# A graph network with a mixture of experts: one-hot operands interleaved by two, nodes kept a step later, and a reordered preparation

## The chip, the cores and the metric

One core of a Trainium2 chip runs the whole program. The metric is the device time of one execution in microseconds (us). Engines in the profile: PE is TensorE (PEld its weight loads), DVE is VectorE, ACT is ScalarE, POOL is GpSimd, SP is SyncE, which here only issues transfers.

## The reference

6250 nodes of 256 features, 200000 edges sorted by target, then a block of four experts whose gates come from an attention over 131072 other edges. Cut to what matters:

```
x = x + gnn(layernorm(x), W, b, (src, dst))
    # xt = xn @ W.T + b;  out[d] = sum over edges (s -> d) of xt[s];  out / (degree + 1)
x = x + ffn(layernorm(x)[None], ..., edge_index)
    # h = x @ W_gat; attention over edges, softmax per target; layernorm; top 2 of 4;
    # experts: gelu(x @ W1[e] + b1[e]) @ W2[e] + b2[e], weighted by the gates
```

## The kernel before

Nodes lie in 49 tiles of 128. The work has four stages, one after another: the preparation, the message-passing loop, the attention levels, the experts. The change touches the first two.

**Preparation** (0 to 169 us). The edges are loaded 1664 to a row into 121 partitions. VectorE packs them (source, target and a tag in one number), takes every 32nd target as a sample and writes two one-hots of it, `hlo` and `hhi`; 52 matmuls of TensorE (L881) count them into a histogram. From it come, through the small steps `running_sums`, `row_counts`, `most_passes` and `step_table` of VectorE and `starts`, `turn_counts` and `sum_steps` of TensorE, the rows at which each tile's edges begin and the number of passes per tile (`info`, announced by `idx_ready`). In the same time each tile of x goes through the layer norm and W: `row_stats` and `coefficients` on VectorE per batch of 7 tiles, ScalarE writes `xs`, TensorE transposes it (`turn_row`, L906) and multiplies it with W (`through_W`, two fp32 matmuls of 256 columns, four entries of L914), ScalarE writes the high half of the result in fp16 (`high`) and VectorE the low half (`low`, L1212). Behind each tile's `low`, `pieces_of(t)` lets VectorE do a piece of other work: the steps above, and the sorting of the attention's edges (`push_back`, `order_back`), with the count of the fullest partition (`count_back`) and `unpack_edges` at its end. The pieces are spread over tiles 1 to 38. The scale `wsc` of the halves needs the maximum of |W| over all partitions, a `partition_all_reduce` of GpSimd (L615); another one gives the largest fill (L617). After the tiles VectorE zeroes a half of the count matrix C (L1306) and copies the turned lo rows (L1314), which SP stores. GpSimd waits for these before it enters the loop.

**The loop** runs 50 steps, one tile of targets and up to 64 edge rows each. A step has 16 blocks (`SCN`), numbered k. For a block VectorE writes one-hots of four edge columns (`one_hots`): `Sl` (L1338, the low part of the source, 4 x 128) and `OHC` (L1340, 4 x 98). Both lie with the column index innermost, so that the compared value has a unit step of four in the inner dimension; TensorE reads either with a step of four elements. It multiplies them (`build`, L951, four matmuls of 98 columns) into one of two PSUM banks, ScalarE copies the counts to C (`evacuate`, L746), and TensorE multiplies C of the step before with the rows of x (`dense`, L959 and L960, six matmuls per block with weights loaded for each). The one-hots have a ring of four buffers: VectorE waits for `built` of four blocks before (L1337), TensorE for `oh_ready`. At fixed k of the step VectorE finishes the node tile of the step before (`ready_node`: degrees, means, `add_mean`, `add_bias`, moments, `normalise` at k = 13), with ScalarE's square root (`deviation`) between; TensorE transposes the result (`turn_xn`, L974) and multiplies it by W_gat (`h_product`, L981), ScalarE copies both out (`keep_xT`, `keep_h`), and GpSimd stores them (`keep`) and fetches the edge rows of the next step (`fetch`, an indirect DMA, L638); TensorE turns these (`turn_edges`, L968) and VectorE takes the keys from them (`take_keys`). All orders are written out by hand; each engine works its list in order.

## Time and profile before

| | us |
|---|---|
| median of 3 runs | 2793.38 (2790.39 to 2793.63) |
| the profiled execution | 2787.8 |
| its span in the trace | 2785.8 |
| preparation, to the first build | 0 to 169.3 |
| loop, 50 steps, to its last block | 169.3 to 1036.5 |
| attention and experts | 1036.5 to 2785.8 |

The median is 0.2% above the profiled execution. A line of the page or of a view names the source line, the engine, the operation, out<-in by the program's names, and shapes; `x4` merges four instructions, whose length runs from the first start to the last end. What stands in brackets is the idle time of the engine ahead of the instruction and what ended it. Matmuls overlap, and their ends are modelled: two lines of TensorE are compared by their starts.

### The profile page before, as it was taken

The numbers are of one execution on the slowest core, as the hardware profiler recorded it, in microseconds if no ns is written. First come the engines' busy times: TensorE is split into PE (matmuls) and PEld (weight loads), VectorE is DVE, ScalarE is ACT, GpSimd is POOL, SyncE is SP. The second block draws the span as 40 slices with busy tenths as digits, with TensorE's granted clock in tenths as the row PEclk, the third lists the DMA queues.
The fourth block names the chain that finished last, engine by engine and source line by source line (L and its number), as shares of the span: only waits on it lengthen the run. The fifth ranks groups of instructions, "written<-read, shape, count | busy, mean of one in ns | idle before, by whom it ended". The sixth has DMA issues, their size and how long they took to land. (4 is left out here: it accounts for less than half of the span.)

```text
span 2785.8 us, 77477 instructions
## 1 busy us (share of the span) xinstructions
PE 2447.3 (88%) x26176; PEld 2076.6 (75%) x26176; DVE 2175.0 (78%) x6940; ACT 1660.6 (60%) x2310; POOL 1067.4 (38%) x1388
## 2 busy tenths in 40 slices
PE   3769999999999993888888888888888759999999
PEld 2559999999999992777777777777777636666666
DVE  6868888888888875888888888888888775556556
ACT  2534444444444444777777777777777645555554
POOL 0012222222222213777777777777777400000000
PEclk9889999999999995999999999999999979999999
DMA  5300000000000004211211211111111120000000
GB/s 148 133 10 24 24 24 24 24 24 24 24 24 25 24 27 127 36 33 35 35 32 36 36 32 36 35 33 36 32 36 32 21 68 15 15 8 15 14 9 17
DMA packets 112470, 97.61 MB, mean 35 GB/s; under 512 B 41851, under 2 KB 96027, under 8 KB 112315
## 3 DMA queue, kind: packets, MB, share of 16 engines
q1 hardware_dynamic: 83675, 85.14, 10.3%
q0 software_dynamic: 28768, 12.15, 4.4%
q8 instruction: 13, 0.21, 0.0%
q14 instruction: 14, 0.11, 0.0%
HBM read 79.84 MB, written 23.76 MB: 37 GB/s over the span
## 5 line engine op out<-in xcount | busy, mean ns | idle before, releaser
L685 POOL DMA_INDIRECT rows<-att_table,istage x848 | 846.1, 998 | 282.7 <-issue 282.4
L1027 PE MATMUL PS<-M,S 128*128 128x260 f16 x6784 | 792.0, 277 | 165.0 <-DVE M L1558 165.0
L1027 PEld LDWEIGHTS PS<-M,S 128*128 128x128 f16 x6784 | 658.0, 98 | 279.9 <-issue 173.0
L746 ACT CAST C<-PS 128x392 f16<-128x392 f32 x800 | 402.7, 503 | 463.4 <-PE PS L951 463.4
L959 PE MATMUL PS<-XR,C 128*128 128x257 f16 x2499 | 603.6, 278 | 0.0
L960 PE MATMUL PS<-XR,C 128*128 128x256 f16 x2499 | 590.1, 272 | 0.0
L798 ACT ACTIVATE ST<-lob,minus_node 128x1024 f16<-128x1024 f16 x432 | 460.0, 1135 | 4.2 <-DMA lob<-lo_rows 4.2
L951 PE MATMUL PS<-OHC,Sl 128*128 128x98 f16 x3200 | 421.0, 266 | 2.2 <-DVE OHC L1340 2.2
L803 ACT ACTIVATE ST<-ST 128x4096 f16<-128x4096 f16 x108 | 390.7, 3617 | 0.1
L1338 DVE TENSOR_TENSOR Sl<-iota_four,low 128x512 f16<-128x512 f16 x800 | 337.1, 421 | 30.9 <-DVE xnb L1387 11.5
L951 PEld LDWEIGHTS PS<-OHC,Sl 128*128 128x128 f16 x3200 | 312.6, 115 | 13.4 <-issue 2.5
L1512 DVE TENSOR_SCALAR S<-iota_lo,estage 128x512 f16<-128x512 f16 x848 | 299.2, 363 | 0.0
L1340 DVE TENSOR_TENSOR OHC<-iota_key,key 128x392 f16<-128x392 f16 x800 | 284.7, 356 | 0.0
L1072 PE MATMUL PS<-AG,W1h 128*128 (+1 forms) x1248 | 267.0, 370 | 17.4 <-DVEq L1657 14.8
L959 PEld LDWEIGHTS PS<-XR,C 128*128 128x128 f16 x2499 | 259.2, 104 | 23.8
L960 PEld LDWEIGHTS PS<-XR,C 128*128 128x128 f16 x2499 | 254.6, 102 | 21.9
L858 ACT ACTIVATE hh<-PS,b1T,esc 128x512 f32<-128x512 f32 (+1 forms) x208 | 155.4, 753 | 193.0 <-PE PS L1072 184.1
L1669 DVE SCALAR_TENSOR_TENSOR hh<-hh,esc 128x512 f16<-128x512 f32 (+1 forms) x208 | 145.3, 720 | 153.4 <-ACT hh L862 153.1
L1084 PE MATMUL PS<-W2h,hh 128*128 128x256 f16 x2352 | 263.2, 272 | 1.5 <-DVE hh L1669 1.5
L1084 PEld LDWEIGHTS PS<-W2h,hh 128*128 128x128 f16 x2352 | 229.7, 98 | 36.6 <-issue 1.9
L1558 DVE TENSOR_TENSOR M<-vh,Hm 128x2080 f16<-128x2080 f16 x212 | 253.8, 1239 | 3.6
L1072 PEld LDWEIGHTS PS<-AG,W1h 128*128 128x128 f16 x1248 | 116.6, 97 | 153.9 <-issue 19.3
(309 smaller groups left out, 2410.0 us busy)
## 6 DMA issues: line engine op xcount, KB each, us to landing
lob<-lo_rows SPq DMA_DIRECT2D x108, 256.0 KB
rows<-att_table,istage POOLq DMA_INDIRECT x848
xin<-x_pad SPq DMA_DIRECT2D x50, 128.0 KB, 2.0
x_next<-xnew SPq DMA_DIRECT2D x50, 128.0 KB, 1.7
XR<-x_next SPq DMA_DIRECT2D x7, 896.0 KB, 11.2
x_pad<-in_x_dram SPq DMA_DIRECT2D x1, 6250.0 KB
out_dram<-XR SPq DMA_DIRECT2D x12, 512.0 KB
W_see<-in_L_ffn_W_dram SPq DMA_DIRECT2D x100, 56.0 KB, 1.8
```

The source lines that it names most:

```text
L685: pool.indirect_dma_start(rows[:, h, k, :], None, atable, bass.IndirectOffsetOnAxis(ap=istage[:, h * BC + k:h * BC + k + 1], axis=0)).then ...
L746: nc.scalar.copy(C[:, h, :, k * CPS * WN:(k + 1) * CPS * WN].rearrange("p a (w r) -> p w a r", r=WN), PS[:, k % 2, 0:CPS * KW].rearrange(" ...
L798: last = nc.scalar.activation(ST[:, h, j, :], lob[:, h, :], ACT.Abs, bias=minus_node[:, j:j + 1])
L803: nc.scalar.activation(flat_st, flat_st, ACT.Relu, bias=1.0, scale=-1.0).then_inc(turned_kept, 1)
L951: last = nc.tensor.matmul(PS[:, k % 2, w * KW:(w + 1) * KW], Sl[:, k % RING, :, w], OHC[:, k % RING, :, w], start=True, stop=True)
L959: nc.tensor.matmul(PS[:, PSY + h, 0:AGW], C[:, h, a, :], X16[:, a, D:2 * D + 1], start=(a == 0), stop=False, skip_group_check=True)
L960: last = nc.tensor.matmul(PS[:, PSY + h, 0:D], C[:, h, a, :], X16[:, a, 0:D], start=False, stop=(a == NHB - 1), skip_group_check=True)
L1027: last = nc.tensor.matmul(PS[:, j, 0:HIV], S[:, h, r, j * P:(j + 1) * P], M[:, h, r, part * HIV:(part + 1) * HIV], start=False, stop=False ...
L1072: last = nc.tensor.matmul(PS[:, c, 0:nt * P], W1h[:, wpart, a, e, c * P:(c + 1) * P], rhs, start=(a == 0 and wpart + xpart == 0), stop=(a ...
L1084: last = nc.tensor.matmul(o, hh[:, e % 2, hpart, c, t * P:(t + 1) * P], W2h[:, wpart, e, c, :], start=(c == 0 and hpart + wpart == 0), sto ...
L1338: vec.tensor_tensor(Sl[:, k % RING, :, :], iota_four[:, :, :], low16[:, k * CPS:(k + 1) * CPS].unsqueeze(1).to_broadcast([P, P, CPS]), ALU ...
L1512: return vec.tensor_scalar(S[:, h, r, :], iota_lo[:, :], estage[:, h, r:r + 1], None, ALU.is_equal)
```

## The change

1. `Sl` and `OHC` are laid out in pairs: [CPS // 2, 128, 2] and [CPS // 2, 98, 2], so that TensorE reads them with a step of two; the iotas they are compared with have two copies in place of four.
2. The bias b is added by a third matmul of `through_W` (one row of ones by `b_bc`). `add_bias` and the second instruction of `means` go, `FIN` is 9, and the scale takes the bias in.
3. `keep` handles a node one step later: `h_product` moves from block 14 to block 4 of the next step, `turn_xn` from 11 to 15, ScalarE's `keep_h` from 15 to 6, `deviation` from 9 to 10, `keep_xT` from 12 to 15. The tile numbers in `latch` get one more place.
4. The preparation: SP loads b and batch 0 of x ahead of the edges. VectorE's edge counting is cut into seven parts behind tiles 0 to 6; the pieces run to tile 46, the side jobs of TensorE stand at tiles 8, 11, 14, 17 and 44. The largest fill is found by a transposing matmul and a reduction in place of GpSimd's reduction. GpSimd zeroes the half of C. GpSimd enters its loop without waiting for the lo rows; `keep` waits for them.

```diff
-        OHC = sb("OHC", [P, RING, KW, CPS], F16, g1)
-        Sl = sb("Sl", [P, RING, P, CPS], F16, g1)
-        iota_four = sb("iota_four", [P, P, CPS], F16, g1)
-        iota_key = sb("iota_key", [P, KW, CPS], F16, g1)
+        OHC = sb("OHC", [P, RING, CPS // 2, KW, 2], F16, g1)
+        Sl = sb("Sl", [P, RING, CPS // 2, P, 2], F16, g1)
+        iota_two = sb("iota_two", [P, P, 2], F16, g1)
+        iota_key = sb("iota_key", [P, KW, 2], F16, g1)
...
+            sp.dma_start(b_bc[:, :], bcast(flat(b), D)).then_inc(w_in, 16)
+            sp.dma_start(xb[:, 0, 0:BT, :], x_t[:, 0:BT, :]).then_inc(xb_in[0], 16)
...
-                sp.dma_start(xb[:, b_ % 3, 0:full, :], x_t[:, b_ * BT:b_ * BT + full, :]).then_inc(xb_in[b_ % 3], 16)
+                if b_ > 0:
+                    sp.dma_start(xb[:, b_ % 3, 0:full, :], x_t[:, b_ * BT:b_ * BT + full, :]).then_inc(xb_in[b_ % 3], 16)
...
-                    sp.dma_start(b_bc[:, :], bcast(flat(b), D)).then_inc(small_loaded, 16)
...
-            pool.wait_ge(fill_ready, 1)
-            nc.gpsimd.partition_all_reduce(fill[:, 1:2], fill[:, 0:1], P, RED.max).then_inc(fill_reduced, 1)
+            pool.wait_ge(etab_stored, 16 * P // GRAIN)
+            pool.wait_ge(hist_done, 1)
+            nc.gpsimd.memset(C[:, 1, :, :].rearrange("p a n -> p (a n)").bitcast(F32), 0.0).then_inc(C_clear, 1)
...
-            def keep(n):
...
+            def keep(n, u=None):
...
+                pool.wait_ge(lo_stored, 32)
...
-                keeps.link(nc.gpsimd.tensor_copy(at[:, 0:D], flat_xT), nc.gpsimd.tensor_copy(latch[:, 0:1], latch[:, 1:2]))
+                shift = [nc.gpsimd.tensor_copy(at[:, 0:D], flat_xT), nc.gpsimd.tensor_copy(latch[:, 0:1], latch[:, 1:2])]
+                if u is not None:
+                    shift.append(nc.gpsimd.tensor_copy(latch[:, 4:5], tiles[:, ds(u, 1)]))
+                keeps.link(*shift)
...
+                return (nc.gpsimd.tensor_copy(H[:, ds(tile, 1), :].rearrange("p a n -> p (a n)"), hst[:, :]),
+                        nc.gpsimd.tensor_copy(latch[:, 2:3], latch[:, 3:4]))
...
-                keeps.link(nc.gpsimd.tensor_scalar(row_idx[:, :], row_at[:, :], float(ALLROWS), None, ALU.min))
+                keeps.link(nc.gpsimd.tensor_scalar(row_idx[:, :], row_at[:, :], float(ALLROWS), None, ALU.min),
+                           nc.gpsimd.tensor_copy(latch[:, 3:4], latch[:, 4:5]))
...
-            pool.wait_ge(etab_stored, 16 * P // GRAIN)
-            pool.wait_ge(ef_done, 2)
-            pool.wait_ge(lo_stored, 32)
...
-                        keeps.link(keep(q0 + p), nc.gpsimd.tensor_copy(latch[:, 2:3], tiles[:, ds(u, 1)]),
+                        keeps.link(*keep(q0 + p, u),
...
-                keeps.link(keep(Q))
+                keeps.link(*keep(Q))
...
-            for n in range(1, 3):
+            for n in range(1, 4):
...
-                    keeps.link(keep(Q + n))
+                    keeps.link(*keep(Q + n))
...
-                act.wait_ge(kept, n + 1)
-                act.wait_ge(h_done, n + 1)
+                act.wait_ge(kept, n + 2)
+                act.wait_ge(h_done, n + 2)
...
-                        if k == 9:
+                        if k == 6:
+                            keep_h(q)
+                        if k == 10:
...
-                        if k == 12:
+                        if k == 15:
...
-                        if k == 15:
-                            keep_h(q)
...
+                keep_h(Q + n)
...
-                keep_h(Q + n)
+            keep_h(Q + 2)
...
+            def turn_fill():
+                pe.wait_ge(fill_ready, 1)
+                nc.tensor.matmul(PS[0:1, 6, 0:P], fill[:, 0:1], identf[:, :], start=True, stop=True).then_inc(fill_reduced, 1)
...
-                    last = nc.tensor.matmul(PS[:, 2 + t % 4, 0:D], xTs[:, t % 2, a * P:(a + 1) * P], WT[:, a, :], start=(a == 0), stop=(a == 1))
+                    nc.tensor.matmul(PS[:, 2 + t % 4, 0:D], xTs[:, t % 2, a * P:(a + 1) * P], WT[:, a, :], start=(a == 0), stop=False)
+                last = nc.tensor.matmul(PS[:, 2 + t % 4, 0:D], ones_row[0:1, :], b_bc[0:1, :], start=False, stop=True)
...
-                for at, do in ((BT, starts), (2 * BT, turn_counts), (3 * BT, sum_steps)):
+                for at, do in ((8, count_hots), (11, starts), (14, turn_counts), (17, sum_steps), (44, turn_fill)):
...
-                    last = nc.tensor.matmul(PS[:, k % 2, w * KW:(w + 1) * KW], Sl[:, k % RING, :, w], OHC[:, k % RING, :, w], start=True, stop=True)
+                    last = nc.tensor.matmul(PS[:, k % 2, w * KW:(w + 1) * KW], Sl[:, k % RING, w // 2, :, w % 2], OHC[:, k % RING, w // 2, :, w % 2], start=True, stop=True)
...
-                        if k == 11:
-                            turn_xn(q)
+                        if k == 4:
+                            h_product(q)
...
-                        if k == 14:
-                            h_product(q)
+                        if k == 15:
+                            turn_xn(q)
...
-            v.wait_ge(w_in, 16)
...
+            v.wait_ge(w_in, 32)
...
+            def count_edges(part):
+                if part == 0:
+                    v.wait_ge(iotas_ready, 1)
+                    v.wait_ge(edges_loaded, 16 * 8)
+                    link(vec.tensor_scalar(dstn[nats, :], dstn[nats, :], FAR, None, ALU.min),
+                         vec.tensor_scalar(srcn[nats, :], srcn[nats, :], N - 1, None, ALU.min))
+                if part == 1:
+                    link(vec.tensor_tensor(turns_back[nats, :], dstn[nats, 0:EPR], dstn[nats, 1:EPR + 1], ALU.is_gt),
+                         vec.tensor_scalar(smp[nats, 0, :], ends_at, 7, None, ALU.arith_shift_right),
+                         vec.tensor_scalar(smp[nats, 1, :], ends_at, P - 1, None, ALU.bitwise_and))
+                if part == 2:
+                    link(vec.tensor_scalar(smp[nats, 1, :], smp[nats, 1, :], 1, None, ALU.arith_shift_right),
+                         vec.tensor_reduce(inv[nats, :], turns_back[nats, :], AX.X, ALU.max),
+                         vec.tensor_scalar(dstn[nats, :], dstn[nats, :], 13, None, ALU.logical_shift_left))
+                if part == 3:
+                    link(vec.tensor_tensor(srcn[nats, :], srcn[nats, :], dstn[nats, :], ALU.bitwise_or),
+                         vec.tensor_copy(smph[nats, :, :], smp[nats, :, :]))
+                if part == 4:
+                    link(vec.tensor_scalar(srcn[nats, :], srcn[nats, :], TAGGED, None, ALU.bitwise_or))
+                    v.sem_inc(rows_packed, 1)
+                if part == 5:
+                    link(vec.tensor_tensor(hlo[nats, :, :], iota_lo[nats, 0:CK].unsqueeze(1).to_broadcast([EROWS, SPR, CK]),
+                                           smph[nats, 1, :].unsqueeze(2).to_broadcast([EROWS, SPR, CK]), ALU.is_equal))
+                if part == 6:
+                    link(vec.tensor_tensor(hhi[nats, :, :], iota_lo[nats, 0:NT].unsqueeze(1).to_broadcast([EROWS, SPR, NT]),
+                                           smph[nats, 0, :].unsqueeze(2).to_broadcast([EROWS, SPR, NT]), ALU.is_equal))
+                    v.sem_inc(hots_ready, 1)
...
+            def most_back():
...
+                v.wait_ge(fill_reduced, 1)
+                link(vec.tensor_reduce(fill[0:1, 1:2], PS[0:1, 6, 0:P], AX.X, ALU.max))
+                link(vec.tensor_scalar(fill[0:1, 2:3], fill[0:1, 1:2], float(FRONT + 2 * BC - 1), None, ALU.add))
+                link(vec.tensor_copy(pairs_i[0:1, 0:1], fill[0:1, 2:3]))
+                link(vec.tensor_scalar(pairs_i[0:1, 1:2], pairs_i[0:1, 0:1], 4, None, ALU.arith_shift_right))
...
-                hops = {1: running_sums, 9: row_counts, 16: most_passes, 23: step_table}
+                hops = {10: running_sums, 13: row_counts, 16: most_passes, 19: step_table, 45: most_back}
+                stages = [(k, j) for k in range(1, 9) for j in range(k - 1, -1, -1)]
+                if t < 7:
+                    count_edges(t)
                 if t in hops:
                     hops[t]()
-                    return
-                if 2 <= t <= 4:
-                    pack_edges(t - 2)
-                if 5 <= t <= 15 and t != 9:
-                    push_back(t - 5 - (t > 9))
-                stages = [(k, j) for k in range(1, 9) for j in range(k - 1, -1, -1)]
-                if 17 <= t <= 35 and t != 23:
-                    first = 2 * (t - 17 - (t > 23))
-                    for k, j in stages[first:first + 2]:
-                        order_back(k, j)
-                if t == 36:
+                elif 7 <= t < 42:
+                    n = t - 7 - sum(1 for h in hops if h < t)
+                    if n < 3:
+                        pack_edges(n)
+                    elif n < 13:
+                        push_back(n - 3)
+                    else:
+                        for k, j in stages[2 * (n - 13):2 * (n - 13) + 2]:
+                            order_back(k, j)
+                elif t == 42:
                     count_back()
-                if t == 38:
+                elif t == 46:
                     unpack_edges()
 
-            assert NT > 38
+            assert NT > 46
...
+            row_scale()
...
-            v.wait_ge(etab_stored, 16 * P // GRAIN)
-            v.wait_ge(hist_done, 1)
-            link(vec.memset(C[:, 1, :, :], 0.0))
-            v.sem_inc(C_clear, 1)
-            v.wait_ge(fill_reduced, 1)
-            link(vec.tensor_scalar(fill[:, 2:3], fill[:, 1:2], float(FRONT + 2 * BC - 1), None, ALU.add))
-            link(vec.tensor_copy(pairs_i[:, 0:1], fill[:, 2:3]))
-            link(vec.tensor_scalar(pairs_i[:, 1:2], pairs_i[:, 0:1], 4, None, ALU.arith_shift_right))
...
-            v.wait_ge(small_loaded, 16 * 7)
+            v.wait_ge(small_loaded, 16 * 6)
...
-                vec.tensor_tensor(Sl[:, k % RING, :, :], iota_four[:, :, :],
-                                  low16[:, k * CPS:(k + 1) * CPS].unsqueeze(1).to_broadcast([P, P, CPS]), ALU.is_equal)
-                vec.tensor_tensor(OHC[:, k % RING, :, :], iota_key[:, :, :],
-                                  key16[:, k * CPS:(k + 1) * CPS].unsqueeze(1).to_broadcast([P, KW, CPS]), ALU.is_equal).then_inc(oh_ready, 1)
+                vec.tensor_tensor(Sl[:, k % RING, :, :, :], iota_two[:, :, :].unsqueeze(1).to_broadcast([P, CPS // 2, P, 2]),
+                                  low16[:, k * CPS:(k + 1) * CPS].rearrange("p (a b) -> p a b", b=2).unsqueeze(2).to_broadcast([P, CPS // 2, P, 2]), ALU.is_equal)
+                vec.tensor_tensor(OHC[:, k % RING, :, :, :], iota_key[:, :, :].unsqueeze(1).to_broadcast([P, CPS // 2, KW, 2]),
+                                  key16[:, k * CPS:(k + 1) * CPS].rearrange("p (a b) -> p a b", b=2).unsqueeze(2).to_broadcast([P, CPS // 2, KW, 2]), ALU.is_equal).then_inc(oh_ready, 1)
...
-                fin.link(vec.tensor_scalar(dgs[:, 2:3], dgs[:, 1:2], wsc[:, 3:4], None, ALU.mult),
-                         vec.tensor_tensor(dgs[:, 3:4], dgs[:, 1:2], acc_y[:, D:D + 1], ALU.mult))
+                fin.link(vec.tensor_scalar(dgs[:, 2:3], dgs[:, 1:2], wsc[:, 3:4], None, ALU.mult))
...
-            def add_bias():
-                fin.mark(vec.scalar_tensor_tensor(xnew[:, :], b_bc[:, :], dgs[:, 3:4], xnew[:, :], ALU.mult, ALU.add))
```

## Rows read from the trace of the kernel before

**Rows 1.** The view by windows: length, busy us (xinstructions) per engine, PE clock, DMA

```profile
41.60:132.00 90.40, 61.87 (x251) 44.05 (x250) 79.39 (x330) 48.40 (x123) 0.35 (x1) 0.85 0.36 121
132.00:144.60 12.60, 11.50 (x54) 9.03 (x54) 4.53 (x10) 9.60 (x24) 0.00 (x0) 0.86 0.01 3
...
169.30:1036.50 867.20, 867.20 (x8452) 811.77 (x8453) 726.65 (x2692) 428.79 (x950) 206.41 (x496) 1.00 0.08 23
```

**Rows 2.** The page of the profile, its first line.

```profile
span 2785.8 us, 77477 instructions
```

**Rows 3.** View by line, 169 to 1037: count, busy, mean ns, idle before

```profile
L951 PE MATMUL PS<-OHC,Sl 128*128 128x98 f16 x3200 | 421.0, 266 | 2.2 <-DVE OHC L1340 2.2
...
L1338 DVE TENSOR_TENSOR Sl<-iota_four,low 128x512 f16<-128x512 f16 x799 | 336.7, 421 | 30.9 <-DVE xnb L1387 11.5 <-DVE mv L1372 10.5 <-PE PS L951 0.9
```

**Rows 4.** Timeline of PE, 500 to 517: start, length (us), instruction

```profile
500.61 0.53 PE L951 MATMUL PS<-OHC,Sl 128*128 128x98 f16 x4
500.96 0.29 PE L959 MATMUL PS<-XR,C 128*128 128x257 f16 x1
...
501.63 0.53 PE L951 MATMUL PS<-OHC,Sl 128*128 128x98 f16 x4
...
515.65 0.53 PE L951 MATMUL PS<-OHC,Sl 128*128 128x98 f16 x4
```

**Rows 5.** Timeline of PE, 1500 to 1530, the attention's look-up

```profile
1500.08 1.76 PE L1017 MATMUL PS<-Tad,ST 128*128 128x52 f16 x64
```

**Rows 6.** Timeline of DVE, 500 to 520: parts of a step

```profile
503.65 0.15 DVE L1356 TENSOR_TENSOR dgs<-dgs,acc_y 128x1 f32<-128x1 f32 x1
503.93 0.43 DVE L1338 TENSOR_TENSOR Sl<-iota_four,low 128x512 f16<-128x512 f16 x1
...
505.55 0.48 DVE L1364 SCALAR_TENSOR_TENSOR xnew<-b_bc,dgs,xnew 128x256 f32<-128x256 f32 x1
505.95 0.42 DVE L1338 TENSOR_TENSOR Sl<-iota_four,low 128x512 f16<-128x512 f16 x1
...
511.88 0.36 DVE L1340 TENSOR_TENSOR OHC<-iota_key,key 128x392 f16<-128x392 f16 x1
...
515.42 0.43 DVE L1338 TENSOR_TENSOR Sl<-iota_four,low 128x512 f16<-128x512 f16 x1
...
516.04 0.42 DVE L1338 TENSOR_TENSOR Sl<-iota_four,low 128x512 f16<-128x512 f16 x1
```

**Rows 7.** View by line, 0 to 290: a constant inner operand

```profile
L1138 DVE TENSOR_TENSOR C<-iota_lo,smph 121x3328 f16<-121x3328 f16 x1 | 3.6, 3624 | 0.2 <-DVE C L1136 0.2
```

**Rows 8.** Timeline of DVE, 0 to 50 and 140 to 160

```profile
15.41 1.08 DVE L1125 TENSOR_SCALAR C<-C 121x1760 int32<-121x1760 int32 x1 [8.39 <-DMA C<-in_src_dram]
...
32.55 0.15 DVE L1188 TENSOR_SCALAR wsc<-wsc 128x1 f32<-128x1 f32 x1 [0.16 <-DVE hhi L1140]
...
41.62 0.48 DVE L1212 SCALAR_TENSOR_TENSOR XR<-PS,wsc,XR 128x256 f16<-128x256 f32 x1 [4.51 <-ACT XR L715]
...
144.09 0.48 DVE L1212 SCALAR_TENSOR_TENSOR XR<-PS,wsc,XR 128x256 f16<-128x256 f32 x1 [0.38 <-ACT XR L715]
...
152.62 0.06 DVE L1422 MEMSET fresh<- 128x1 f32 x1 [2.77 <-issue]
```

**Rows 9.** Timeline of POOL, 0 to 60 and 118 to 175

```profile
16.36 1.15 POOL L615 PARTITION_ALL_REDUCE wsc<-wsc  x1 [9.81 <-issue]
...
162.62 0.25 POOL L636 TENSOR_SCALAR row_idx<-row_at 64x1 int32<-64x1 f32 x1 [7.74 <-issue]
```

**Rows 10.** Timeline of PE, 0 to 60 and 130 to 175

```profile
48.08 0.44 PE L906 MATMUL PS<-identf,xs 128*128 128x128 f32 x2 [2.43 <-ACT xs L723]
...
54.28 0.69 PE L906 MATMUL PS<-identf,xs 128*128 128x128 f32 x2 [3.69 <-ACT xs L723]
...
136.72 1.04 PE L914 MATMUL PS<-WT,Sl 128*128 128x256 f32 x4
...
166.60 0.48 PE L968 MATMUL PS<-identf,eb 128*128 128x128 f32 x1 [16.17 <-DMA eb<-edge_rows,row_idx]
```

More of the change, by code:

```diff
@@ L1398, in ready_node @@
                     add_mean(n)
-                if k == 8:
-                    fin.catch()
-                    add_bias()
                 if k == 9:
@@ L1446, in _ @@
                         ready_node(Q + n, k)
-            v.wait_ge(kept, Q + 3)
+            v.wait_ge(kept, Q + 4)
             v.wait_ge(xstored, Q * 16 + 48)
```

67 lines of the change are left out of this document (27 added, 40 removed).

## The prediction

> **What bounds the kernel now.** I read the busy time by stage first. The message-passing loop (50 steps, 16 blocks each) takes 867.2 us, a third of the span; the preparation ahead of it takes 169.3 us [rows 1]. All that the diff touches lies in these two; what comes after (the attention levels and the experts) is only started earlier or later. The profiled execution took 2787.8 us, of which the span is 2785.8 [rows 2]; the three timed runs have a median of 2793.4, so I work out a difference and apply it to both.
>
> In the loop TensorE shows 867.20 busy of 867.20 at a granted clock of 1.00, VectorE 726.65 [rows 1]. Of TensorE one must not read the busy share but starts: matmuls overlap. A block is four build matmuls (L951, 98 columns) and six dense ones (256 or 257 columns). It starts at 500.61, its dense part at 500.96, the next block at 501.63 [rows 4]: 0.35 us for the build, 0.67 for the dense part, 1.02 in all. Sixteen blocks are 16.3; the mean step is 867.2 / 50 = 17.3, so about 1.0 goes to the transposes and the H product. The dense matmuls move 256 columns in 0.11 us, 2.3 columns per ns. At that pace 98 columns would take 0.042, but a build matmul takes 0.35 / 4 = 0.088. The look-up of the attention stage loads 128 weights and moves 52 columns in 1.76 / 64 = 0.028 [rows 5], both operands contiguous. So the build pays for something that is neither its columns nor a weight load as such: both its operands are read with a step of four elements.
>
> Then VectorE. Of 799 Sl instructions (L1338) the whole loop shows 0.9 us of waiting for TensorE's build, and TensorE's builds show 2.2 us of waiting for VectorE [rows 3]. Neither waits for the other: two engines with the same step. I followed VectorE through one step for this: a pair of one-hots takes 0.62 from start to start (515.42 to 516.04), and from the last OHC (511.88, plus 0.27 until the next instruction could start) to the first Sl of the next step (515.42) go 3.3 us of loop entry and key taking [rows 6]. Sixteen pairs are 9.9; what is left of 17.3, 4.1, is node work between them. As almost none of it is waiting for TensorE, VectorE is no engine with 16% to spare; its gaps are its own issue and its own chained waits. That is the reading on which the forecast turns.
>
> **Part 1: operands interleaved by two.** It halves the steps of both build operands. TensorE's bounds for a build matmul: 0.042 (its columns at the dense pace) and 0.088 (nothing changes). I take 0.045, since halving the step would halve 0.088 if the time goes with the length of memory passed over, and columns bound it there. Build 0.18, block 0.85, TensorE's step 17.3 - 16 x 0.17 = 14.6. The sum takes this 14.6 only to show that TensorE drops out as the bound.
>
> The Trainium skill ("SBUF — State Buffer", section "Door 1: The DMA port swizzle") speaks against this: an access pattern gets full bandwidth as long as two accesses fall in each 16-byte line, which fp16 at a step of four does already. By it the build would have nothing to gain; the sum would be that of rival (a), 2781; the 0.088 against 0.028 [rows 4, 5] speak against the rule.
>
> On VectorE the two one-hot instructions write as many elements as before (512 and 392), with an inner run of two in place of four. No row shows a run of two. Bounds: as now, 421 ns for 512 elements [rows 3], or element by element as L1138 does, where the compared value is constant along the inner run: 3328 in 3.62 us, 1.09 ns each [rows 7]. I take "as now": the inner run still has a unit step in all three operands, as L1338 has and L1138 has not.
>
> **Part 2: the bias goes through W.** Per step VectorE loses add_bias, 505.55 to 505.95, 0.40, and the second instruction of means (L1356): 503.65 to 503.93 is 0.28 with the wait behind it, of which about 0.07 goes, as the wait then follows L1355 [rows 6]. With 0.05 that VectorE spends on waiting for the standard deviation (my estimate, from pair starts that differ by so much from step to step), VectorE's own step is 17.3 - 0.05 - 0.47 = 16.8. TensorE at 14.6 no longer covers it: **VectorE sets the step, and the build's gain of 2.7 us per step is cut to 0.5**. 50 x 0.5 = **-25.5 us** (bounds -28 and, if TensorE stays at 17.3, 0).
>
> **Part 3: delayed keeping.** TensorE's H product moves to block 4 of the next step and its transposes to block 15, ScalarE's copies with them, GpSimd's keep one step later with one more 1-element copy per link. Nothing is added to the loop on TensorE or VectorE. VectorE's normalise waits for ScalarE's deviation, now behind block 10's evacuation; VectorE is at block 13 then and TensorE less than a block behind, which by my count leaves some 0.4 us. At cost nothing; if that cover is gone, at most the 0.5 of part 2. At the loop's end TensorE trails VectorE's last pair (511.88) by 3.4 us today (its block starts at 515.65) [rows 4, 6]; with TensorE waiting for pairs it trails by under 1: **-2.5**. The two nodes after the loop lose add_bias from a serial chain, and one more kept node waits for nothing that isn't there: **-1**.
>
> **Part 4: the start of the loop.** VectorE is ready for step 0 at 152.9 (L1422 at 152.62), but the first transposed edges come at 166.60, behind a GpSimd that begins its fetch at 162.62 after 7.74 us of issue [rows 8, 9, 10]. By the code GpSimd waits for the stored lo rows before its loop, and these follow VectorE's last copies, just ahead of 152.62. The diff puts this wait behind the fetch, into keep, and the end of the preparation no longer gates it: the 7.74 us pass while VectorE still works. What is queued behind the new wait is the fetch for step 1, needed in block 12 of step 0, some 13 us on. The transposes end at 167.1 [rows 10]; 167.1 - 152.9 = **-14.2**. The zeroing of C (2.7, with 0.6 of wait) leaves VectorE for a GpSimd idle there, and three small instructions move up into tile 45: **-3.3**.
>
> **Part 5: the rows before it.** VectorE's first row is at 41.62 [rows 8]. Edge counting stands ahead of it, 15.41 to 32.55, 17.1 us. Now x is loaded first; the scale is what holds the first row, and that needs GpSimd's reduction, 16.36 + 1.15 [rows 9], then 1.3 for scale and ScalarE: 18.8. That the scale now takes the bias in as well, one more load and two small instructions, is over before 16.36. The edges, behind x in SP's queue, may land 1 us later than 15.4 and aren't missed. From there: VectorE's busy time of 41.6 to 144.6, 79.4 + 4.5 = 83.9 [rows 1], plus 17.1, brings 119.8. Its gaps there are 11.0 before 132.0 and 8.1 after, where its pieces have run out [rows 1]. I keep 9 of the first. The last 8.1 shrink to 3, as pieces now reach tile 46. New gaps: TensorE's four side jobs now stand at tiles 8, 11, 14 and 17 and wait for VectorE's tiles 6, 10, 13 and 16, where before five or six tiles lay between. Each stop costs VectorE the job (0.2 to 3 us) and one row's products and evacuation, 3.5 on average: 14. The bias is a third matmul beside two of 256 columns in fp32 that take 1.04 [rows 10]: +0.5 per tile on TensorE, 24 us in all, of which VectorE's own 1.7 per tile hides most: 5. Sum: 119.8 + 9 + 3 + 14 + 5 = 150.8, against 144.6: **+6**. The bounds are wide: +16 if TensorE is at half clock at each stop, -4 if the stops cost half. The four edge stores wait for the packed rows, now at about 35, and x batch 3 behind them in SP's queue is needed at tile 15, about 70: hidden, with over 10 us to spare.
>
> **Sum:** -25.5 - 2.5 - 1 - 14.2 - 3.3 + 6 = -40.5. The profiled execution becomes 2747, the median 2753.
>
> **Rivals.**
> (a) TensorE stays the bound: the step of two costs the build as much as four did. The loop then keeps 17.3, and only parts 4 and 5 with 1 us of part 3 are left: -12.5, 2781. For it speaks that no row shows a step of two; against it that any gain over 0.5 us per step (8 ns per build matmul) already hands the bound to VectorE. This is also where the skill's line rule leads.
> (b) VectorE's one-hots fall to one element at a time: about 0.27 more for 512 elements and 0.20 for 392, 0.47 x 800 = +376 on the forecast: 3129. For it: VectorE would be the bound, so nothing hides it, and no row shows a run of two; against it: runs of four go at twice L1138's pace. It decides from 0.05 per pair, which by 800 gives back the whole gain of 40.5.
> (c) TensorE's clock falls inside the loop. With VectorE as the bound TensorE idles about 2.3 us once per step, at the wrap. In the preparation an idle time of 2.43 left a transpose pair at 0.44, one of 3.69 brought it to 0.69 [rows 10]: 2.3 is on the safe side. If it fell, the first four blocks would take 0.6 more each, 2.4 against 2.3 of slack: about nothing up to 0.5 per step, at worst 2778.
> (d) The preparation is 16 longer rather than 6: 2763.
>
> **How the numbers follow.** Forecast, with (d) in it: 0.68. (a) 0.16, (b) 0.06, (c) 0.05, other 0.05. The likeliest case's own range is 2738 to 2768. Adding (a) and (c) the range is 2736 to 2786; (b) and the rest stay out. 0.2%, about 5.6 us, is what a measurement of this kernel can tell from no change. Faster 0.86; same 0.05 (a with a preparation that gains nothing); slower 0.09 (b and others).
>
> **What would show it.** Right: TensorE waits for L1340 once per step; a build lasts about 0.18; pair starts still lie 0.62 apart; steps of 16.8; the first L968 no longer the last to come; first row near 19, last near 151. Wrong: a build still 0.35 (a), a pair over 0.65 (b), blocks of 1.6 after each wrap (c), or stops of over 5 us at tiles 8, 11, 14 and 17.

## The result, and the profile after

The changed kernel takes 2808.84 us (median of 5, 2805.71 to 2812.05) against 2792.14 for the one before: a ratio of 1.0069, 95% interval 1.0058 to 1.008. It is 17 us slower where 39 us faster were forecast. The profiled execution has a span of 2810.3 against 2785.8, 24.5 us more; the parts below are made against these two.

The page's first line and the view by windows of the kernel after (length, then busy us and instructions of PE, PEld, DVE, ACT, POOL, then PE clock, DMA share, GB/s); they answer to [rows 1, 2]:

```profile
span 2810.3 us, 77713 instructions
...
60.00:200.60 140.60, 135.15 (x322) 77.95 (x323) 67.80 (x285) 46.98 (x114) 1.85 (x4) 0.50 0.18 61
...
207.50:1058.00 850.50, 756.57 (x8451) 667.27 (x8452) 717.96 (x2591) 427.57 (x950) 241.73 (x602) 0.98 0.08 24
```

From 60.0 to 200.6 TensorE is busy 135 of 141 us at a granted clock of 0.50, the lower level of 1.2 GHz, and VectorE has work for half of the time. The rows of the preparation were bound by VectorE before and are bound by TensorE now. The timeline of PE shows a row among the first ones, the histogram's matmuls, a row at the upper level and then the stop after which the lower one stays:

```profile
20.56 0.69 PE L920 MATMUL PS<-identf,xs 128*128 128x128 f32 x2
...
24.03 0.69 PE L920 MATMUL PS<-identf,xs 128*128 128x128 f32 x2
...
42.45 2.97 PE L891 MATMUL PS<-hhi,C 121*64 121x49 f16 x52 [0.99 <-DVEq L1170]
...
48.50 0.44 PE L920 MATMUL PS<-identf,xs 128*128 128x128 f32 x2
...
50.36 0.44 PE L920 MATMUL PS<-identf,xs 128*128 128x128 f32 x2
...
60.59 0.45 PE L898 MATMUL PS<-hist,tri 64*64 64x49 f32 x2 [8.30 <-DVEq L1185]
...
61.61 0.69 PE L920 MATMUL PS<-identf,xs 128*128 128x128 f32 x2
62.09 1.91 PE L928 MATMUL PS<-WT,Sl 128*128 128x256 f32 x4
63.93 1.22 PE L929 MATMUL PS<-b_bc,ones_row 1*128 1x256 f32 x2
65.08 0.69 PE L920 MATMUL PS<-identf,xs 128*128 128x128 f32 x2
```

A row takes 50.36 - 48.50 = 1.86 us from start to start up there and 65.08 - 61.61 = 3.47 after the stop of 8.3. The first rows, from 17 us on and ahead of every new stop, take the same 3.47 (20.56 to 24.03), although the clock column reads 1.00 there. The upper level comes only behind the 52 matmuls of the histogram, which hold no matmul of the bias. In the kernel before, a stop of 3.69 us left the same fall behind it [rows 10], but its mean clock over the rows was 0.85 [rows 1]: there the clock came back each time. Here it does not, through 140 us in which TensorE hardly waits.

The timeline of DVE, for [rows 8] (first and last low half, the first one-hot):

```profile
18.17 0.48 DVE L1241 SCALAR_TENSOR_TENSOR XR<-PS,wsc,XR 128x256 f16<-128x256 f32 x1 [0.66 <-ACT XR L723]
...
200.10 0.48 DVE L1241 SCALAR_TENSOR_TENSOR XR<-PS,wsc,XR 128x256 f16<-128x256 f32 x1 [0.32 <-ACT XR L723]
...
206.67 0.42 DVE L1370 TENSOR_TENSOR Sl<-iota_two,low 128x512 f16<-128x512 f16 x1
```

With these and the same points of the kernel before (last low half 144.09, first Sl 168.46, last Sl 1030.94, first instruction behind the loop's nodes 1056.08), the time divides so:

| stretch | before | after | forecast | measured |
|---|---|---|---|---|
| start to last low half | 144.1 | 200.1 | +6 | +56.0 |
| to the first Sl | 24.4 | 6.6 | -17.5 | -17.8 |
| to the last Sl | 862.5 | 848.9 | -25.5 | -13.5 |
| to the end of the loop's nodes | 25.1 | 22.9 | -3.5 | -2.2 |
| the rest | 1729.7 | 1731.7 | 0 | +2.0 |
| sum | 2785.8 | 2810.3 | -40.5 | +24.5 |

The loop by line (as [rows 3]), and the wrap of one step (the change from its last block to the next step's first), PE first, then DVE, then POOL:

```profile
L1370 DVE TENSOR_TENSOR Sl<-iota_two,low 128x512 f16<-128x512 f16 x800 | 355.7, 445 | 30.4 <-DVE xnb L1415 11.2 <-PE PS L966 6.1 <-DVE mv L1400 5.0
...
L966 PE MATMUL PS<-OHC,Sl 128*128 128x98 f16 x3200 | 284.1, 211 | 97.0 <-DVE OHC L1372 96.8
```

```profile
549.89 0.36 PE L966 MATMUL PS<-OHC,Sl 128*128 128x98 f16 x4 [2.14 <-DVE OHC L1372]
550.09 0.27 PE L974 MATMUL PS<-XR,C 128*128 128x257 f16 x1
...
550.74 0.35 PE L966 MATMUL PS<-OHC,Sl 128*128 128x98 f16 x4
```

```profile
547.99 0.25 DVE L1363 TENSOR_SCALAR keyf<-kint,base_of 128x64 f32<-128x64 int32 x1 [0.24 <-DVE lowi L1361]
...
548.64 0.83 DVE L1370 TENSOR_TENSOR Sl<-iota_two,low 128x512 f16<-128x512 f16 x1
```

```profile
548.56 0.64 POOL L637 TENSOR_TENSOR AG<-xT,AG 128x256 f32 x1 [0.28 <-POOL latch L635]
```

TensorE now waits 96.8 us of the loop for OHC, once per step; the build takes 0.20 from its start to the first dense one, the block 0.85. The mean of an Sl went up from 421 to 445 ns, because of one Sl per step: 0.83 in place of 0.42, with GpSimd's subtraction beside it. Of the 47 steps between the first and the last, by the starts of their first builds, 25 last 16.81 to 16.86 (mean of all 17.06); the other 22 come in twos, 17.4 and 17.2, one pair every fourth or fifth step. What such a pair begins with:

```profile
276.67 0.50 PE L966 MATMUL PS<-OHC,Sl 128*128 128x98 f16 x4 [2.14 <-DVE OHC L1372]
...
278.25 0.53 PE L966 MATMUL PS<-OHC,Sl 128*128 128x98 f16 x4
...
279.86 0.43 PE L966 MATMUL PS<-OHC,Sl 128*128 128x98 f16 x4
```

Two blocks of 1.58 and 1.61 in place of 0.85, then the upper level again. Later in that step VectorE waits for the standard deviation, which ScalarE writes behind its copy of a block that now comes late:

```profile
288.21 0.16 DVE L1414 RECIPROCAL rstd<-std 128x1 f32<-128x1 f32 x1 [0.71 <-ACT std L760]
```

This wait of 0.71 stands in each of the 11 steps with a fall, 7.8 us together, and no other step of the loop has one over 0.1.

### The profile page after: what moved, and what is told of

It is laid out like the page before. It is cut to its first block and busy times, and to the rows that moved or that the text cites. A ratio compares the mean times of both kernels' runs of the same rounds, so it can differ in the third digit from the quotient of the medians.

```text
span 2810.3 us, 77713 instructions
## 1 busy us (share of the span) xinstructions
PE 2431.7 (87%) x26280; PEld 1975.6 (70%) x26280; DVE 2163.1 (77%) x6838; ACT 1661.7 (59%) x2311; POOL 1107.5 (39%) x1499
## 3 DMA queue, kind: packets, MB, share of 16 engines
q1 hardware_dynamic: 83675, 85.14, 10.3%
## 5 line engine op out<-in xcount | busy, mean ns | idle before, releaser
L975 PE MATMUL PS<-XR,C 128*128 128x256 f16 x2499 | 602.9, 276 | 0.0
L1370 DVE TENSOR_TENSOR Sl<-iota_two,low 128x512 f16<-128x512 f16 x800 | 355.7, 445 | 30.4 <-DVE xnb L1415 11.2
L966 PE MATMUL PS<-OHC,Sl 128*128 128x98 f16 x3200 | 284.1, 211 | 97.0 <-DVE OHC L1372 96.8
L966 PEld LDWEIGHTS PS<-OHC,Sl 128*128 128x128 f16 x3200 | 228.7, 99 | 137.7 <-issue 110.7
L1088 PE MATMUL PS<-AG,W1h 128*128 (+1 forms) x1248 | 267.2, 370 | 17.5 <-DVEq L1682 15.1
L974 PEld LDWEIGHTS PS<-XR,C 128*128 128x128 f16 x2499 | 249.6, 100 | 25.9
L975 PEld LDWEIGHTS PS<-XR,C 128*128 128x128 f16 x2499 | 245.5, 98 | 24.2
```

Source lines behind the costliest of these rows:

```text
L966: last = nc.tensor.matmul(PS[:, k % 2, w * KW:(w + 1) * KW], Sl[:, k % RING, w // 2, :, w % 2], OHC[:, k % RING, w // 2, :, w % 2], start= ...
L974: nc.tensor.matmul(PS[:, PSY + h, 0:AGW], C[:, h, a, :], X16[:, a, D:2 * D + 1], start=(a == 0), stop=False, skip_group_check=True)
L975: last = nc.tensor.matmul(PS[:, PSY + h, 0:D], C[:, h, a, :], X16[:, a, 0:D], start=False, stop=(a == NHB - 1), skip_group_check=True)
L1088: last = nc.tensor.matmul(PS[:, c, 0:nt * P], W1h[:, wpart, a, e, c * P:(c + 1) * P], rhs, start=(a == 0 and wpart + xpart == 0), stop=(a ...
L1370: vec.tensor_tensor(Sl[:, k % RING, :, :, :], iota_two[:, :, :].unsqueeze(1).to_broadcast([P, CPS // 2, P, 2]), low16[:, k * CPS:(k + 1) * ...
```

## The experiments

**The preparation.** Theory 1: the matmul that adds the bias uses one of 128 rows of the array, and rows of work that contain it never bring the clock back. Theory 2: the new stops at tiles 8 to 17 do it, whatever a row consists of.

*no_bias_matmul* leaves the bias out of the result:

```diff
-                    nc.tensor.matmul(PS[:, 2 + t % 4, 0:D], xTs[:, t % 2, a * P:(a + 1) * P], WT[:, a, :], start=(a == 0), stop=False)
-                last = nc.tensor.matmul(PS[:, 2 + t % 4, 0:D], ones_row[0:1, :], b_bc[0:1, :], start=False, stop=True)
+                    last = nc.tensor.matmul(PS[:, 2 + t % 4, 0:D], xTs[:, t % 2, a * P:(a + 1) * P], WT[:, a, :], start=(a == 0), stop=(a == 1))
```

> The changed kernel without the third matmul of each row of the preparation (the bias by a row of ones); the bias is left out of the result. In the changed kernel the last low half ends at 200.5 us, and from 60.6 us on every matmul runs at half speed (transposes 0.69 us a pair, granted clock 0.50). Theory 1, the matmul with one active row of 128 keeps the clock down: without it the clock comes back some 7 us after each stop, as in the kernel before (low at 54.28, high at 61.31), its mean from 80 to 140 is about 0.8, the last low half comes at about 148 and the kernel takes about 2757. Theory 2, the new stops at tiles 11, 14 and 17 let the clock fall and it stays down whatever the row consists of: the clock reads 0.50 from 60 on; a row is 0.48 + 1.84 = 2.32 us instead of 3.47, the last low half comes at about 155 to 160, the kernel takes about 2768.

*bias_128_rows*:

```diff
-ones_row[0:1, :], b_bc[0:1, :]
+identf[:, :], b_bc[:, :]
```

> The changed kernel, with the bias matmul made from the 128x128 identity and the bias in all 128 partitions in place of one row of ones and one row of bias: same 256 columns in fp32, same number of instructions, same result, 128 active rows for 1. Theory 1 (one active row keeps the clock down): the clock comes back after the stops, a row takes about 1.86 us, as it did in the changed kernel from 48.5 to 50.4, the last low half comes at about 155, the kernel takes about 2765. Theory 2 (stops, or a third fp32 matmul as such): granted clock 0.50 from 60 on, a row of 3.47 us, last low half at 200, 2809.

*bias_fp16* (b16 holds the bias as a high and a low half in fp16, and 128 columns of 1/128):

```diff
-                last = nc.tensor.matmul(PS[:, 2 + t % 4, 0:D], ones_row[0:1, :], b_bc[0:1, :], start=False, stop=True)
+                for a in range(2):
+                    last = nc.tensor.matmul(PS[:, 2 + t % 4, 0:D], b16[:, 2 * D:2 * D + P], b16[:, a * D:(a + 1) * D], start=False, stop=(a == 1))
```

> The changed kernel, with the bias added by two fp16 matmuls (the bias split into two halves, weights of 1/128 in all rows) in place of one fp32 matmul of one row. At full clock they should take 0.22 us a row, where the one-row matmul took 0.62 at full and 1.15 at half clock. Theory 1 (the one-row matmul keeps the clock down): last low half at about 150, about 2760. Theory 2 (the stops keep it down): granted clock 0.50 from 60 on, a row of 2.32 + 0.43 = 2.75 us, last low half at about 172, about 2780.

*before_plus_bias_matmul* is the kernel before, in whose `through_W` this stands behind the two matmuls (which no longer stop the sum), with b loaded first; its result has the bias twice:

```diff
+                last = nc.tensor.matmul(PS[:, 2 + t % 4, 0:D], ones_row[0:1, :], b_bc[0:1, :], start=False, stop=True)
```

> The kernel before with the one-row bias matmul added behind the two of W, in the old order of the preparation; the bias is added twice in the result. Theory 1 (the one-row matmul keeps the clock down): in the old order too the clock falls at the first wait and stays at 0.50 with a TensorE that is busy all the time; 49 rows of 3.47 from 38 us on end near 210, the first build comes near 225, the kernel takes about 2848. Theory 2 (the new stops do it): the clock stays about 0.85, a row costs 0.6 more of which VectorE's work hides a part, and the kernel takes 2795 to 2810.

| | time | clock, 60 to 140 | last low half |
|---|---|---|---|
| the changed kernel | 2808.84 | 0.50 | 200.1 |
| no_bias_matmul | 2755.05, ratio to before 0.9875 (0.9859 to 0.9892) | 0.83 | 145.7 |
| bias_128_rows | 2762.75 (one run) | 0.90 | 152.7 |
| bias_fp16 | 2756.84, ratio 0.988 (0.9864 to 0.9897) | 0.88 | 146.9 |
| before_plus_bias_matmul | 2854.92 (one run) | (below) | 212.1 |

Windows of bias_128_rows, which has the same columns, type and number of instructions as the changed kernel, and its timeline of PE (two rows at the upper level, then a stop):

```profile
60.00:140.00 80.00, 60.35 (x266) 47.91 (x265) 58.02 (x259) 40.21 (x101) 1.85 (x4) 0.90 0.32 107
```

```profile
46.39 0.38 PE L920 MATMUL PS<-identf,xs 128*128 128x128 f32 x2
...
47.90 0.38 PE L920 MATMUL PS<-identf,xs 128*128 128x128 f32 x2
...
68.85 0.25 PE L904 MATMUL PS<-identf,pcf 64*49 64x64 f32 x1 [2.65 <-DVEq L1197]
...
69.31 1.82 PE L928 MATMUL PS<-WT,Sl 128*128 128x256 f32 x4
70.92 1.06 PE L929 MATMUL PS<-b_bc,identf 128*128 128x256 f32 x2
...
73.37 0.59 PE L929 MATMUL PS<-b_bc,identf 128*128 128x256 f32 x2
```

After its stop the clock falls (1.82, 1.06) and is back some 4 us later (0.59). Its first rows come up by 19.14 us, where those of the changed kernel stay at 3.47 until the histogram. A second difference is not the clock's: at the upper level a row takes 1.51 here (46.39 to 47.90) and 1.86 with the one-row matmul. Why one active row is also slower there, no run shows. And the kernel before with the one-row matmul, in the old order of the preparation:

```profile
60.00:140.00 80.00, 80.00 (x195) 46.53 (x195) 41.39 (x183) 29.55 (x72) 0.00 (x0) 1.00 0.21 73
```

```profile
59.82 0.69 PE L908 MATMUL PS<-identf,xs 128*128 128x128 f32 x2
60.30 1.91 PE L916 MATMUL PS<-WT,Sl 128*128 128x256 f32 x4
62.15 1.22 PE L917 MATMUL PS<-b_bc,ones_row 1*128 1x256 f32 x2
```

Its clock column reads 1.00 here, but its matmuls last as long as those that read 0.50 in the changed kernel (0.69, 1.91, 1.22), and no transpose in its rows is as short as those of the upper level: go by durations. The old order doesn't save it, and in the new order the rows without a one-row matmul end where the rows of the kernel before do (145.7 for 144.1). Theory 2 has fallen: with the new stops and no one-row matmul the clock comes back, and with the one-row matmul the first rows are slow ahead of any of these stops; all four times came within 7 us of what theory 1 gave.

The Trainium skill ("TensorE: Matmul & The Clock Gate", section "Part 1: The HAM clock gate (the "warmup" mystery)") says that the throttled state is the default and that activity releases it. The runs agree for bias_128_rows; in the changed kernel 140 us of matmuls with no more than short waits released nothing, so an engine that is busy in the profile is not by that alone one that gets its clock back.

**The wrap of the loop.** *clock_kept*:

```diff
             def build(q, k):
+                if k == 0:
+                    for _ in range(10):
+                        nc.tensor.matmul(PS[:, 4, 0:D], X16[:, 0, 0:P], X16[:, 0, 0:D], start=True, stop=True)
```

> The changed kernel, with ten matmuls of 256 fp16 columns into an unused bank (1.1 us at full clock, result unused) behind each step's last dense matmul, ahead of the first build. In the changed kernel TensorE stands idle there for about 2.6 us, the clock falls after some of these waits (12 steps of 48, the first two blocks then 1.58 and 1.61 in place of 0.85), and these steps and the next last 17.4 and 17.2 in place of 16.85. Theory 1, the idle time at the wrap lets the clock fall and this costs the loop some 11 us: with 1.5 us of idle time left no step's first block is over 0.9, all steps take 16.85, the loop 838 in place of 849, the kernel 2798. Theory 2, the falls come with something else and the longer steps are VectorE's: no step changes, 2809.

2798.08 us (ratio to before 1.003, 1.0019 to 1.0041), 10.8 less than the changed kernel. All steps but the first and the last take 16.81 to 16.87, the loop's window reads a clock of 1.00, and the idle time ahead of the first build is 1.05:

```profile
207.50:1048.00 840.50, 789.32 (x8938) 706.86 (x8939) 715.32 (x2592) 428.76 (x950) 262.35 (x601) 1.00 0.08 24
```

```profile
277.44 0.36 PE L969 MATMUL PS<-OHC,Sl 128*128 128x98 f16 x4 [1.05 <-DVE OHC L1375]
```

Work that computes nothing made the kernel faster by 11 us. *both* is bias_fp16 with the same ten matmuls:

> The changed kernel with the bias by two fp16 matmuls (as in bias_fp16, 2757) and the ten matmuls at the wrap of each step (as in clock_kept). If the two losses are independent: the preparation of bias_fp16 (first Sl at 153) and a loop of 838: 2757 - 11 = 2746. If the preparation already leaves the clock in another phase and only the wrap matters: between 2746 and 2757.

2743.72 (ratio 0.9844, 0.9831 to 0.9857), steps of 16.82, first Sl at 151.6. It was forecast at 2746 for two losses that don't depend on each other, and the time is within 3 us of that.

**GpSimd's subtraction.** *kept_earlier* is *both* with the transposes on TensorE and ScalarE's copy of them one block earlier:

```diff
-                        if k == 15:
+                        if k == 14:
                             turn_xn(q)
...
-                        if k == 15:
+                        if k == 14:
                             keep_xT(q)
```

> The version of both (2744) with TensorE's transposes of the normalised node and ScalarE's copy of them at block 14 in place of 15. In the changed kernel the Sl of block 0 takes 0.83 to 0.87 us in 36 steps and that of block 1 in 12 more, where every other takes 0.42, and each time GpSimd's subtraction AG<-xT,AG runs beside it; together 20 us of VectorE. Theory 1, VectorE and GpSimd get in each other's way and the collision is a matter of time: one block (0.85 us) earlier the subtraction ends at about 548.3 where the first Sl begins at 548.6, the long Sl are gone, steps take 16.42 in place of 16.83, the kernel 2744 - 20 = 2724. Theory 2, the first Sl of a step is long for a reason of its own (first write of the ring, or the copy of low16 just before it): no change, 2744. Rival to both: the subtraction meets VectorE's small instructions instead, and what Sl gains these lose: 2735 to 2744.

2735.95 (ratio 0.9808, 0.9794 to 0.9822): faster than *both* by 8, and the fastest kernel of this case. Of the 21 us by which Sl ran over its 0.42 in *both*, 0.6 are left. Its loop by line, DVE, and the same wrap on DVE and POOL:

```profile
L1379 DVE TENSOR_TENSOR Sl<-iota_two,low 128x512 f16<-128x512 f16 x799 | 335.7, 420 | 36.2 <-DVE xnb L1424 17.5 <-PE PS L973 10.5 <-DVE mv L1409 0.4
...
L1372 DVE TENSOR_SCALAR keyf<-kint,base_of 128x64 f32<-128x64 int32 x49 | 22.2, 454 | 11.6 <-DVE lowi L1370 11.6
```

```profile
501.04 0.46 DVE L1372 TENSOR_SCALAR keyf<-kint,base_of 128x64 f32<-128x64 int32 x1 [0.24 <-DVE lowi L1370]
```

```profile
500.78 0.67 POOL L638 TENSOR_TENSOR AG<-xT,AG 128x256 f32 x1 [0.28 <-POOL latch L636]
```

The subtraction now runs beside keyf, which takes 454 ns for 259 in the changed kernel. Steps went from 16.82 to 16.60: the 0.42 that Sl lost came back, and half of it was paid again. Theory 1 had the mechanism, the rival (2735 to 2744) the size. The Trainium skill ("SBUF — State Buffer", section "SBUF: two separate sides") has the rule for it: VectorE and GpSimd share a port pair that goes to one of them for a whole instruction, for VectorE's instructions with two inputs in SBUF among others. The trace agrees. A Sl that begins 0.08 us into a subtraction of 0.64 takes 0.83; one that begins 0.17 into 0.68 takes 0.79 (before_two, below); one that begins 0.24 into 0.70 takes 0.74 (310.17 in the changed kernel). Each is 0.13 to 0.15 shorter than the rest of the subtraction and a whole Sl of 0.42 together, which fits a one-hot that gets next to nothing done before GpSimd has finished. keyf has one tensor and one column as inputs and was delayed too; which ports it uses, no trace shows.

**The loop's parts alone.** *before_two* is the kernel before with the interleave of two in `Sl`, `OHC`, the iotas, `one_hots` and `build`, and no more.

> The kernel before with the interleave of two and nothing else. My theory: two engines have the same step, so TensorE's gain (0.17 a block, 2.7 us a step) leaves VectorE's own step of 17.26 as the bound: steps of 17.26, minus 2.5 us in the loop, minus up to 2.5 for the shorter lag at its end, 2785 to 2788. Rival, VectorE's gaps were waits for TensorE: steps of about 16.4 or less, 2745 or less. Third, the clock falls at the wrap, where TensorE would be idle for about 3 us: steps up to 17.9, 2800 or more.

2774.57 (ratio 0.9948, 0.9933 to 0.9963). This missed, on the good side: VectorE's steps take 16.86 with `add_bias` still in them, and in every second one from the eighth on 17.28. TensorE's clock falls here too, behind a wait of 1.8 us for the normalised node. Timelines of PE, POOL and DVE at such a place:

```profile
521.26 0.69 PE L974 MATMUL PS<-identf,xnb 128*128 128x128 f32 x2 [1.80 <-DVEq L1388]
```

```profile
525.31 0.68 POOL L628 TENSOR_TENSOR AG<-xT,AG 128x256 f32 x1 [0.19 <-POOL latch L627]
```

```profile
525.48 0.79 DVE L1338 TENSOR_TENSOR Sl<-iota_four,low 128x512 f16<-128x512 f16 x1
```

Behind a fall GpSimd gets the transposed node later, and its subtraction starts 0.17 ahead of the first Sl; without a fall it starts 1.2 ahead and is over. All 21 falls of this loop are followed by such a Sl of 0.79, and apart from the last step no other first Sl is long: here a fall of TensorE's clock costs VectorE 0.42, by way of GpSimd. Views by line of DVE in the loop, of the kernel before and then of before_two:

```profile
L1331 DVE TENSOR_SCALAR keyf<-kint,base_of 128x64 f32<-128x64 int32 x49 | 19.0, 388 | 11.6 <-DVE lowi L1329 11.6
L1422 DVE MEMSET fresh<- 128x1 f32 x48 | 2.8, 59 | 63.4 <-issue 63.4
```

```profile
L1331 DVE TENSOR_SCALAR keyf<-kint,base_of 128x64 f32<-128x64 int32 x49 | 12.5, 255 | 11.6 <-DVE lowi L1329 11.6
L1422 DVE MEMSET fresh<- 128x1 f32 x48 | 2.8, 59 | 51.3 <-issue 51.3
```

VectorE's wrap in the kernel before held 0.38 that wasn't its own: (63.4 - 51.3) / 48 = 0.25 at the loop's entry, under "issue", and 0.13 in keyf, beside the same subtraction. The first is gone with a faster TensorE; what it waited for there the profile doesn't show, and it stays open.

*after_four* is the changed kernel with the interleave of four; *Sl_four* and *OHC_four* have four in one operand each.

> The changed kernel with the interleave of four put back in Sl, OHC and the iotas. If TensorE with 0.35 us a build is the bound again: steps of 17.31 as before, the loop 13 us longer than the changed kernel's and its lag at the end 2.5 more, 2809 + 15 = 2824, and no step in which the clock falls. If VectorE without add_bias and the rest of the reordering had given the gain: steps below 17.1, 2809 to 2815.

> The changed kernel with Sl (the operand that is loaded as weights) at a step of four elements again and OHC (the operand that moves, 98 columns) at two. If the cost of the step lies in the moving operand, a build is still 0.18 us and nothing changes, 2809. If it lies in the weights: 0.35 us a build, steps of 17.3, 2824. If each has half: 0.27, TensorE's step 16.0, still below VectorE's 16.8: 2809, with blocks of 0.93 in the middle of a step.

> The reverse: OHC (moving) at a step of four again, Sl (weights) at two. If the cost lies in the moving operand: 0.35 us a build, steps of 17.3, 2824. If it lies in the weights: 0.18, 2809. If each has half: 0.27, 2809.

| | time (one run) | starts within a build, ns | step |
|---|---|---|---|
| Sl_four | 2809.66 | 47, 49, 50 | 16.87 (median) |
| OHC_four | 2838.58 | 71, 91, 91 | 17.62 |
| after_four | 2848.47 | 73, 92, 92 | 17.67 |

The whole cost of the step lies in the moving operand. Timelines of PE, Sl_four and then OHC_four:

```profile
601.99 0.35 PE L966 MATMUL PS<-OHC,Sl 128*128 128x98 f16 x4
602.18 0.27 PE L974 MATMUL PS<-XR,C 128*128 128x257 f16 x1
```

```profile
601.47 0.53 PE L966 MATMUL PS<-OHC,Sl 128*128 128x98 f16 x4
601.82 0.29 PE L974 MATMUL PS<-XR,C 128*128 128x257 f16 x1
```

But 2824 was expected for OHC_four and after_four, and steps of 17.31; they are 17.62 and 17.67. What the rows show beside it: in after_four two Sl per step are long (95 of 800, 31 us in all; one of 800 in the kernel before), and VectorE waits for the deviation in every step, where the changed kernel does so only behind a fall and at the loop's end:

```profile
L1414 DVE RECIPROCAL rstd<-std 128x1 f32<-128x1 f32 x50 | 8.2, 164 | 27.2 <-ACT std L760 27.2
```

That is about 0.54 a step. So with TensorE at its old speed the delayed keeping of part 3 seems to cost what it doesn't cost behind part 1; no run has part 3 without the others, and the split of the 0.36 isn't shown.

**The start of the loop.** *gate_back* is bias_fp16 with

```diff
             pool.wait_ge(idx_ready, 1)
+            pool.wait_ge(ef_done, 2)
+            pool.wait_ge(lo_stored, 32)
             pool.sem_inc(eb_turned, 1)
```

> bias_fp16 with GpSimd's two waits (ef_done, lo_stored) put back ahead of its loop, where the kernel before has them. My theory: 7.7 us of GpSimd's entry into the loop, the fetch and its landing come behind VectorE's last copy again, and the first Sl comes 14 us later than in bias_fp16 (153.1): 167, the kernel 2771. Rival: the wait was covered, as rows and copies end later than GpSimd's loads in any case: 153, 2757.

2773.76 (one run), against 2756.84. Its timeline of DVE:

```profile
168.26 0.23 DVE L1368 TENSOR_SCALAR kint<-PS 128x64 int32<-128x64 int32 x1 [14.54 <-PE PS L989]
```

The wait of 14.5 for the transposed edges is back, and its first Sl is 16.4 us late (169.5 for 153.1). Of these 2.3 lie in its rows, which end that much later, and 14.1 behind them.

## Why the prediction was wrong

**Part 1 was right.** A block takes 0.85 and VectorE sets the step, both as forecast; a pair of one-hots still lies 0.61 apart. The matmul starts are 46 to 49 ns for the 0.045 taken. The rule of the Trainium skill on 16-byte lines ("SBUF — State Buffer", section "Door 1: The DMA port swizzle"), weighed there, fits the operand that is loaded as weights (Sl_four) and not the one that moves (OHC_four). Rivals (a) and (b) didn't come. The price of (b) was worked out wrongly: 904 elements at 1.09 ns [rows 7] are 0.99 for a pair that takes 0.62 [rows 6], 0.37 more and not 0.47, and runs of four go at 0.82 ns an element [rows 3], not at twice L1138's pace.

**Part 2 gave the right step by a wrong sum.** 16.8 was forecast, 16.84 is what an undisturbed step takes. But "some 0.5 less" is 0.47 + 0.05 as forecast, then 0.38 more from the wrap (before_two), then 0.42 lost to the subtraction: 17.31 - 0.52 - 0.38 + 0.42 = 16.83. The claim "almost none of it is waiting for TensorE" read only the waits with a name; 0.25 that went with a faster TensorE stood under "issue". And 50 x 0.5 is 25, not the 25.5 of the sum.

**Part 3, "nothing is added to the loop on TensorE or VectorE", failed.** I counted what VectorE and TensorE issue, and where GpSimd's queue moves, but not what runs beside what once `keep` lands at VectorE's first one-hots: 20 us over the loop. The cover of "some 0.4 us" for the deviation held in the undisturbed steps and was gone in the 11 with a fall. Behind the loop, -2.2 for -3.5: in the list of ScalarE `keep_h` of the first node after the loop now stands ahead of its deviation, and VectorE waits 7.8 us for that.

**Rival (c) came, at a price that I had put at nothing.** I set 2.3 us of idle time "on the safe side" from the pair behind one wait of 2.43. The same trace had a wait of 2.49 behind which the first pair was still fast and the second row slow:

```profile
66.41 0.44 PE L906 MATMUL PS<-identf,xs 128*128 128x128 f32 x2 [2.49 <-ACT xs L723]
...
68.22 1.91 PE L914 MATMUL PS<-WT,Sl 128*128 128x256 f32 x4
```

Of the 48 waits at the wraps, 37 were 2.0 to 2.2, and the clock fell after 11 of these; the other 11, each in the step behind a fall, were 1.2, and it fell after none. A fall made two blocks slow by 0.75 each, not four by 0.6. These 1.5 us are less than the slack of the wrap, and the steps grew all the same: (17.06 - 16.84) x 47 = 10.3, and 10.8 by clock_kept. The sum took TensorE's slack as the only cover. But a late TensorE also makes ScalarE's deviation late, and 7.8 of the 10.3 are VectorE's wait for it, 11 times 0.71, where part 3 had counted 0.4 of cover. Up to 0.5 per step was my bound, 25 us, and this lies in it.

**Part 4 was right.** -17.5 forecast, -17.8 measured, and gate_back gives 14.1 of it back.

**Part 5 is the step that failed and that decided the result.** "+0.5 per tile on TensorE, 24 us in all, of which VectorE's own 1.7 hides most: 5" prices the third matmul at the upper clock. For a matmul with 128 active rows that is nearly right: bias_128_rows ends its rows 7.0 later than no_bias_matmul, and without the bias the rows end at 145.7, where the sum without it gives 145.8. The terms of that sum (9, 3 and 14 us of gaps) weren't measured one by one, so a part of this closeness may be luck. The first row came at 18.17 for 18.8. What the sum had no term for is that TensorE doesn't come back from half speed in a stream of rows with this matmul: neither in the first rows nor in all those behind the long stop. They end at 200.1, those of bias_128_rows at 152.7, 47.4 earlier, with the same columns and the same number of instructions. By the rows at the upper level at most 49 x 0.35 = 17 of these (an estimate, from 1.86 and 1.51 a row) would be there at that level too. My worst case, "+16 if TensorE is at half clock at each stop", took for granted that the clock comes back, as it does in [rows 10], where no matmul of one row is among the rows.

Put together: forecast -40.5, plus 50 from part 5, plus 12 in the loop (10.3 of it the falls), plus 1 behind it, plus 2 in stages that weren't touched, is +24.5.

## What to carry to other kernels

Before a matmul with one active row goes into a stream, give it all 128 rows (an identity or a constant as weights): same columns, and here 46 us less. When a change makes TensorE wait where it didn't, price the clock by how many of the waits end in a fall, follow what the slow blocks delay on the other engines, and try cheap work in the gap. To see whether the clock fell, read several matmuls behind a wait and not the first alone. When GpSimd's tensor work moves in time, look at what VectorE runs at the moment at which it will land.

## What was not expected of the hardware

- Busy for 140 us, and never back at 2.4 GHz: 0.50 from 60.0 to 200.6, with one matmul in three of a row on one partition.
- A matmul of one active row and 256 fp32 columns also makes a row longer at the upper level, 1.86 for 1.51 with 128 active rows.
- A moving fp16 operand of 98 columns costs 71 to 92 ns at a step of four elements, 46 to 49 at two; the weights at four cost next to nothing (47 to 50).
- A wait of 2.0 to 2.2 us made the clock fall at some wraps and not at others (11 of 37), one of 1.2 or 1.05 at none.
- GpSimd's subtraction of 0.64 us doubles a one-hot of 0.42 that starts beside it, and also delays an instruction of 64 columns from 0.26 to 0.45.
- The clock column can read 1.00 over a stretch whose matmuls last as long as at 0.50 (before_plus_bias_matmul, 60 to 140; the changed kernel, 17 to 42).
